# Adding x to the output planes by accumulating DMAs instead of by identity products

## The diff under test

The four loads of x into the planes and all 16 identity products go. Every plane now has its base or its sum without x written to SBUF by ScalarE, and GpSimd then issues, for each pair of planes, a transfer that reads 512 KB of x in DRAM and adds it to the pair in place (`add_x`). For planes 8 to 15 it waits for the copied bases and runs ahead of the mix, in GpSimd's program before the making of `mix_block`; for planes 0 to 7 it waits for `first_out` and stands behind it, and the stores of these planes wait for it. `KEPT` goes: all 8 planes of the second half have a base made ahead, and VectorE adds all 8. TensorE gets 20 pairs of transposes that follow the last 20 steps of chain 0, and 20 steps in place of 8 ahead of the end of chain 1.

```diff
@@ -49,8 +49,7 @@
 QUARTERS, QUARTER = 4, P // 4
 PLANES = TILES * QUARTERS
 GROUP_PLANES = PLANES // GROUPS
-KEPT = 2
-ADDED = GROUP_PLANES + KEPT
+PAIRS = PLANES // 2
 
 
 
@@ -63,7 +62,7 @@
 TURN_TILE, PROJECT_TILE = {10: 0, 16: 1, 24: 2}, {14: 0, 18: 1}
 CONSTANTS_AT = 6
 BY_PRODUCT = 2
-WARM_BLOCKS, WARM_STEPS, WARM_END = 18, 8, 12
+WARM_BLOCKS, FIRST_WARM_STEPS, WARM_STEPS, WARM_END = 18, 20, 20, 12
 WARM_UP = 40
 
 ALONE_STEPS = 81
@@ -190,7 +189,7 @@
         w_in = [sem(f"w_in{i}") for i in range(RING)]
         x_in = [sem(f"x_in{i}") for i in range(PASS_UNITS)]
         base_in, wall_in, wb_in = sem("base_in"), sem("wall_in"), sem("wb_in")
-        planes_in = [sem(f"planes_in{t}") for t in range(TILES)]
+        x_added = [sem(f"x_added{p}") for p in range(PAIRS)]
         cond_grouped = sem("cond_grouped")
         ident_zero, ident_ready = sem("ident_zero"), sem("ident_ready")
         minus_ready, masks_ready = sem("minus_ready"), sem("masks_ready")
@@ -223,7 +222,7 @@
         mix_block_ready = sem("mix_block_ready")
         late_block_ready = sem("late_block_ready")
         mixed = sem("mixed")
-        first_out, kept_out, added_out = sem("first_out"), sem("kept_out"), sem("added_out")
+        first_out, added_out = sem("first_out"), sem("added_out")
         stored = sem("stored")
 
         block = ctx.enter_context(nc.Block())
@@ -261,12 +260,6 @@
             sp.dma_start(wall_last[:], wall[:, LAST * STREAM_CHUNKS:, :]
                          ).then_inc(wall_last_in, 16)
             sp.dma_start(base_sb[:], base.to_broadcast([P, NLOGIT + 1])).then_inc(base_in, 16)
-
-            sp.wait_ge(acc_done, STREAMS * TILES)
-            for t in range(TILES):
-                sp.dma_start(planes[:, t * QUARTERS:(t + 1) * QUARTERS, :],
-                             xr[t, :, :].rearrange("p (q c) -> p q c", c=C)
-                             ).then_inc(planes_in[t], 16)
 
             for j in range(LAST, -1, -1):
                 if j == LAST:
@@ -279,14 +272,11 @@
                                  rows[q * QUARTER:(q + 1) * QUARTER, :, :]
                                  ).then_inc(cond_grouped, 16)
             for n in range(0, GROUP_PLANES, 2):
-                sp.wait_ge(first_out, n + 2)
+                sp.wait_ge(x_added[n // 2], 16)
                 sp.dma_start(out[n // 2, :, :].rearrange("p (e c) -> p e c", c=C),
                              planes[:, n:n + 2, :]).then_inc(stored, 16)
             for n in range(GROUP_PLANES, PLANES):
-                if n < ADDED:
-                    sp.wait_ge(kept_out, n - GROUP_PLANES + 1)
-                else:
-                    sp.wait_ge(added_out, n + 1 - ADDED)
+                sp.wait_ge(added_out, n + 1 - GROUP_PLANES)
                 sp.dma_start(out[n // 2, :, n % 2 * C:(n % 2 + 1) * C], planes[:, n, :]
                              ).then_inc(stored, 16)
             sp.wait_ge(stored, (GROUP_PLANES // 2 + GROUP_PLANES) * 16)
@@ -317,6 +307,18 @@
                     w_raw[:, unit % RING, :], None, wt,
                     bass.IndirectOffsetOnAxis(ap=row_of[:, unit:unit + 1], axis=0)
                 ).then_inc(w_in[unit % RING], 16)
+
+            def add_x(pair, done, count):
+
+                pool.wait_ge(done, count)
+                t, q = divmod(2 * pair, QUARTERS)
+                nc.gpsimd.dma_start(
+                    planes[:, 2 * pair:2 * pair + 2, :],
+                    xr[t, :, q * C:(q + 2) * C].rearrange("p (q c) -> p q c", c=C),
+                    accum_op=ALU.add).then_inc(x_added[pair], 16)
+
+            for pair in range(GROUP_PLANES // 2, PAIRS):
+                add_x(pair, base_ready, 2 * pair + 2 - GROUP_PLANES)
 
             tt = nc.gpsimd.tensor_tensor
             pool.wait_ge(rows_turned, JOBS)
@@ -336,6 +338,8 @@
                 for q in range(0, QUARTERS, 2):
                     block_of(tt, mix_block, t, first_own, slice(q, q + 2)
                              ).then_inc(mix_block_ready, 1)
+            for pair in range(GROUP_PLANES // 2):
+                add_x(pair, first_out, 2 * pair + 2)
 
         @block.scalar
         def _(act):
@@ -509,8 +513,9 @@
                                      ).then_inc(y_copied, 1)
 
             def copy_base(n):
-                act.wait_ge(base_summed, n - ADDED + 1)
-                nc.scalar.activation(planes[:, n, :], turn_ps[(n - ADDED) % 2][:], ACT.Copy
+                m = n - GROUP_PLANES
+                act.wait_ge(base_summed, m + 1)
+                nc.scalar.activation(planes[:, n, :], turn_ps[m % 2][:], ACT.Copy
                                      ).then_inc(base_ready, 1)
 
             def copy_spread():
@@ -524,11 +529,6 @@
                 act.wait_ge(mixed, n + 1)
                 nc.scalar.activation(planes[:, n, :], mix_bank[n % len(mix_bank)][:], ACT.Copy
                                      ).then_inc(first_out, 1)
-
-            def copy_kept_out(n):
-                act.wait_ge(mixed, n + 1)
-                nc.scalar.activation(planes[:, n, :], mix_bank[n % len(mix_bank)][:], ACT.Copy
-                                     ).then_inc(kept_out, 1)
 
             for u in range(PASS_UNITS):
                 x_high(u)
@@ -598,13 +598,11 @@
             pre_low(3)
             copy_y(2)
             copy_y(3)
-            for n in range(ADDED, PLANES):
+            for n in range(GROUP_PLANES, PLANES):
                 copy_base(n)
             copy_spread()
             for n in range(GROUP_PLANES):
                 copy_first_out(n)
-            for n in range(GROUP_PLANES, ADDED):
-                copy_kept_out(n)
 
         @block.vector
         def _(dve):
@@ -855,7 +853,7 @@
 
             def add_base(n):
                 dve.wait_ge(mixed, n + 1)
-                dve.wait_ge(base_ready, n - ADDED + 1)
+                dve.wait_ge(x_added[n // 2], 16)
                 tt(planes[:, n, :], mix_bank[n % len(mix_bank)][:], planes[:, n, :], ALU.add
                    ).then_inc(added_out, 1)
 
@@ -1029,11 +1027,8 @@
                 t = n // QUARTERS
                 pe.wait_ge(y_block_ready, (t + 1) * STREAMS)
                 pe.wait_ge(y_copied, t + 1)
-                pe.wait_ge(planes_in[t], 16)
-                nc.tensor.matmul(bank[:], y_block[:, t, n % QUARTERS, :], y_sb[:, t, :],
-                                 start=True, stop=False)
-                return nc.tensor.matmul(bank[:], ident[:], planes[:, n, :], start=False,
-                                        stop=whole)
+                return nc.tensor.matmul(bank[:], y_block[:, t, n % QUARTERS, :], y_sb[:, t, :],
+                                        start=True, stop=whole)
 
             def begin(n):
 
@@ -1042,7 +1037,7 @@
                 sum_base(n, mix_bank[n % len(mix_bank)], False)
 
             def base_of(n):
-                m = n - ADDED
+                m = n - GROUP_PLANES
                 if m >= 2:
                     pe.wait_ge(base_ready, m - 1)
                 else:
@@ -1073,13 +1068,11 @@
                 bank, before = mix_bank[n % len(mix_bank)], n - len(mix_bank)
                 m, pair = n - GROUP_PLANES, (n - GROUP_PLANES) // (QUARTERS // 2)
                 t, q = divmod(m, QUARTERS)
-                if n >= ADDED and before < GROUP_PLANES:
-                    pe.wait_ge(first_out, before + 1)
-                elif n >= ADDED:
-                    pe.wait_ge(kept_out, before - GROUP_PLANES + 1)
+                if before >= GROUP_PLANES:
+                    pe.wait_ge(added_out, before - GROUP_PLANES + 1)
                 pe.wait_ge(late_block_ready, pair + 1)
                 nc.tensor.matmul(bank[:], late_block[:, t, q, :], rows_of(n),
-                                 start=(n >= ADDED), stop=True).then_inc(mixed, 1)
+                                 start=True, stop=True).then_inc(mixed, 1)
 
             def keep_warm(number, bank):
                 for _ in range(number):
@@ -1174,11 +1167,14 @@
             for n in range(2, len(mix_bank) - 2):
                 begin(n)
             branch(GROUP_TILES + 1)
-            for n in range(ADDED, PLANES):
+            for n in range(GROUP_PLANES, PLANES):
                 base_of(n)
-            pe.wait_ge(base_ready, PLANES - ADDED)
+            pe.wait_ge(base_ready, PLANES - GROUP_PLANES)
             begin(len(mix_bank) - 2)
             begin(len(mix_bank) - 1)
+            for left in range(FIRST_WARM_STEPS, 0, -1):
+                pe.wait_ge(chain_step[0], CHAIN - left)
+                keep_warm(2, logit_ps)
             spread_matrix(0)
             pe.wait_ge(spread_copied, 1)
             keep_warm(WARM_BLOCKS, logit_ps)
@@ -1187,8 +1183,6 @@
                 if n >= len(mix_bank):
                     begin(n)
                 mix_first(n)
-            for n in range(GROUP_PLANES, ADDED):
-                begin(n)
 
             pe.wait_ge(first_out, GROUP_PLANES)
             for left in range(WARM_STEPS, 0, -1):
```

## What the kernel has to compute

```python
# per batch item: x is 512 x 2048, four streams of C = 512 channels
cond  = x @ weight[adapter].T                       # 512 x 2048
norm  = cond * rsqrt(mean(cond * cond) + eps)
H_res = sinkhorn(norm @ W_res.T + base)             # 4 x 4 per token, 50 iterations
H_pre, H_post = softmax(norm @ W_pre.T + ..), softmax(norm @ W_post.T + ..)
H_res = (1 - g) * I + g * H_res
y     = (sum over j of H_pre[j] * cond[j]) @ W_branch        # 512 x 512
out   = x + (H_res mixed over the streams of cond) + (H_post spread of y)
```

## Baseline

| what | value |
|---|---|
| median of the timed executions | 293.07 us (291.69, 293.07, 311.05) |
| the profiled execution's own time | 292.12 us |
| its span on the slowest core, core 4 | 290.1 us (cores: 286.0 to 290.1 us) |
| busy on core 4 | PE 278.3, DVE 159.4, ACT 107.1, POOL 42.1 us |
| granted TensorE clock, mean of a core | 0.988 to 1.000 |

### Its profile

How to read it: one execution, slowest core, us unless ns; L and a number is a source line. 1 busy time by engine, 2 the same in 40 slices (tenths; PEclk the granted TensorE clock), 3 DMA queues, 4 the chain that set the end, 5 groups by cost and what they waited for, 6 DMA issues and landing times.

```text
span 290.1 us, 3736 instructions; the slowest of 8 cores (286.0 to 290.1 us)
## 1 busy us (share of the span) xinstructions
PE 278.3 (96%) x1280; PEld 215.9 (74%) x1280; DVE 159.4 (55%) x733; ACT 107.1 (37%) x192; POOL 42.1 (15%) x48
## 2 busy tenths in 40 slices
PE   7579999999999999999999999999999999999995
PEld 7457888888887888888888778887898955445472
DVE  0348637453341027324009301686899999998855
ACT  1355627181250064232047413173537603314210
POOL 4134614312111211211120000000000000004000
PEclk9998999999999999999999999999999999999999
DMA  2898994422332242233222000000994991001507
GB/s 72 233 315 259 320 331 171 146 73 72 108 111 72 72 133 89 72 111 106 75 72 72 0 2 0 0 2 1 296 339 92 215 203 21 0 1 72 219 23 266
DMA packets 9570, 35.10 MB, mean 121 GB/s; under 512 B 1616, under 2 KB 1744, under 8 KB 8400
## 3 DMA queue, kind: packets, MB, share of 16 engines
q1 hardware_dynamic: 4944, 18.09, 21.0%
q0 software_dynamic: 4608, 16.78, 17.5%
HBM read 26.47 MB, written 4.19 MB: 106 GB/s over the span
## 4 chain that ended last, share of the span: by engine, by line
PE 90%; DMA 6%; ACT 2%; DVE 1%; issue 0%; DVEq 0%
PE acc L912 57%; PE turn_ps L1002 5%; PE turn_ps L1022 4%; PE acc L1107 3%; PE turn_ps L1033 2%; PE turn_ps L1035 2%; DMA w_raw<-wt,row_of 2%; DMA x_raw<-xt 2%; PE acc L1033 2%; PE acc L1035 2%; PE acc L1081 2%; PE acc L1067 2%; PE acc L942 1%; DMA ids_sb<-ids 1%; PE acc L1086 1%; PE logit_ps L948 1%
## 5 line engine op out<-in xcount | busy, mean ns | idle before, releaser
L912 PE MATMUL acc<-x_hi,w_hi 128*128 128x512 f32 x176 | 68.6, 390 | 0.0
L912 PE MATMUL acc<-x_hi,w_lo 128*128 128x512 f32 x176 | 68.5, 389 | 0.0
L912 PE MATMUL acc<-x_lo,w_hi 128*128 128x512 f32 x176 | 68.5, 389 | 0.0
L628 DVE TENSOR_TENSOR w_lo<-w_raw,w_hi 128x1024 fp32r<-128x1024 f32 x32 | 38.7, 1222 | 53.8 <-ACT w_hi L360 50.8
L316 POOL DMA_INDIRECT w_raw<-wt,row_of x32 | 38.0, 1188 | 112.4 <-PE acc L912 91.9
L912 PEld LDWEIGHTS acc<-x_hi,w_hi 128*128 128x128 f32 x176 | 33.0, 188 | 7.5
L912 PEld LDWEIGHTS acc<-x_hi,w_lo 128*128 128x128 f32 x176 | 33.0, 188 | 7.0
L912 PEld LDWEIGHTS acc<-x_lo,w_hi 128*128 128x128 f32 x176 | 33.0, 188 | 7.0
L360 ACT ACTIVATE w_hi<-w_raw 128x1024 fp32r<-128x1024 f32 x31 | 32.1, 1050 | 9.0 <-DMA w_raw<-wt,row_of 9.0
L912 PE MATMUL acc<-w_hi,x_hi 128*128 128x512 f32 x64 | 25.6, 400 | 0.0
L912 PE MATMUL acc<-w_hi,x_lo 128*128 128x512 f32 x64 | 25.0, 391 | 0.0
(11 more groups left out here) (164 smaller groups left out, 356.9 us busy)
## 6 DMA issues: line engine op xcount, KB each, us to landing
x_raw<-xt SPq DMA_DIRECT2D x8, 512.0 KB, 7.4
planes<-xr SPq DMA_DIRECT2D x4, 1024.0 KB, 10.3
grouped<-cond_rows SPq DMA_DIRECT2D x12, 256.0 KB, 5.9
out<-planes SPq DMA_DIRECT2D x4, 512.0 KB, 2.8
out<-planes SPq DMA_DIRECT2D x8, 256.0 KB, 2.0
wb_raw<-wb SPq DMA_DIRECT2D x1, 1024.0 KB, 11.0
grouped<-cond_last SPq DMA_DIRECT2D x4, 256.0 KB, 15.3
w_raw<-wt,row_of POOLq DMA_INDIRECT x32, 4.2
```

Source lines behind the costliest of these rows:

```text
L628: tt(w_lo[:, slot, :, :], w_raw[:, slot, :].rearrange("p (k c) -> p k c", k=UNIT_CHUNKS), w_hi[:, slot, :, :].bitcast(F32), ALU.subtract). ...
L912: mm = nc.tensor.matmul(acc[part][:], halves[a][:, cut], whole[b], start=(chunk == 0 and m == 0), stop=(chunk == CHUNKS - 1 and m == 2))
```

## Forecast, written ahead of the run

The prediction took VectorE's chain 1 to bound the end, so removing about 14 us of TensorE work and adding hidden transfers summed to about zero, up to 1.5 us more: 293.2 us, 8 times in 10 between 291.2 and 297.0.

## Measured

The kernel now needs 1.2% more time.

| | before | after |
|---|---|---|
| median of all timed executions | 292.38 us (290.22 to 311.19, 6) | 294.98 us (294.34 to 315.56, 6) |
| ratio | | 1.0115, 95% interval 1.0081 to 1.0149 |

The change makes the kernel slower by 1.15%, about 3.4 us of 292.4. In some executions of either kernel, the profiled one of after among them (cores 2 to 5), cores run at a granted clock of 0.88 to 0.90 and the time is some 20 us longer, so ratios and the times of the experiments are those of the other executions, and all rows of after are those of core 1 (span 291.0 us, clock 0.985), beside core 1 of before (288.4 us, 0.998).

A forecast was written before the change was run, and what follows sets the result against it.

The forecast's parts named there:

- the end waits for VectorE's chain 1: Last third: the end waits for VectorE's chain 1, last step at 277.21 us, not for TensorE; no step gets shorter.
- 14 us of TensorE work: Ahead of chain 1's end: 16 identity products, 0.86 us each, leave TensorE and become idle time there.
- The two more additions of VectorE: Second half's mixes: two additional VectorE additions, 0.69 us each, fit into the 0.86 us between mixes.
- The premise: VectorE sets the pace of the last third: 90% busy or more in every slice from about 218 us on.
- the spread for chain 0 would come about a microsecond earlier: End of first half: spread may move from 260.18 to about 259 us, which nothing waits for.
- The sum of about zero: Whole kernel: work taken off TensorE wins nothing at the end, with up to 1.5 us more if idle TensorE loses clock.
- the term for the new transfers: First half's last addition: issued near 271 us, 4.2 us plus a 2.8 us store, stored near 279 us, before 282 us.
- the rival that named them: First half's additions: 7 us or more of queue each, delaying second half's stores; about 300 us; slower overall given 0.16.
- The strongest way to a slower end: Four additions from 265 us end at 293 us or later, second half's stores behind them in SyncE's order; about 300 us.
- an idle TensorE could lose clock: Ahead of chain 1's end: idle TensorE loses clock and the 20 warm steps lag the chain, up to 1.5 us more.

## Looking back

### Why the prediction missed its sum and held its range

- That the end waits for VectorE's chain 1, so that 14 us of TensorE work ahead of it win nothing, held. With the identity products gone the last addition starts 9.8 to 9.9 us behind the last step of chain 1, and before it was 9.8 to 10.0 us. The two more additions of VectorE cost nothing there either. The premise was read too widely: VectorE is 90% busy in every slice only until about 261 us, then 80 to 90%, and 50 to 60% from about 275 us on, around the chain's end. That the spread for chain 0 would come about a microsecond earlier did not hold: on the same core it started at 258.85 us where it was 258.43 us, behind the 20 new pairs of transposes, which TensorE began at 254.48 us and did for 4.5 us.
- The sum of about zero (293.2 us, from 293.07 us measured before) did not hold: the kernel became slower by 1.15% (1.0081 to 1.0149), about 3.4 us. The step that failed is the term for the new transfers. It took 4.2 us to landing, the figure of the indirect loads, for the last accumulating transfer of the first half, issued near 271 us, and had it stored near 279 us (271, 4.2 and 2.8 make 278), ahead of the second half's stores. The transfer was issued at 271.10 us and landed at about 282 us, 10.9 us later.
- That the result lay in the range all the same (291.2 to 297.0 us) is owed to the range's width: no term of the sum stood for 3 us of dearer transfers, and the rival that named them put the time at about 300 us.
- **The main cause** is the time that accumulating transfers take of the DMA engines. Where only they ran, the engines were full (share 1.03) at 205 GB/s; stores filled them at 337 to 391 GB/s. By the busy time of GpSimd's queue an addition of 512 KB took 2.8 to 3.0 us of the engines and a plain load of the same bytes 1.5 to 1.6 us. The four additions of the first half take 10 to 12 us of the engines (an estimate, 2.6 to 3.0 us each) from 267 us on, and 4.2 MB of stores come on top, so the engines, half idle there before (0.46 to 0.48 at 269 to 273 us), are full nearly to the end (share 0.90 or more in every 2 us from 267 to 289 us but for 0.58 at 281 to 283 us), and the span ends 6.0 to 6.6 us after the last addition starts, where it was 3.1 to 3.6 us. With plain loads of the same bytes after the same waits the ratio was 1.0019 (0.9993 to 1.0045), and with the additions of the first half taken out (their x again by identity products) the stretch from the last addition to the end fell to 3.1 to 3.8 us.
- The Trainium skill (Collectives: The Full Stack, "The bandwidth ceiling: the fold count and why AG ≠ RS ≠ AR") says of the ReduceScatter collective that it is slower than AllGather's plain copies since its add reads two sources, not since the addition costs cycles, and gives a measured ratio of 1.93. The case differs (a ring of four ranks there, transfers within one core here), but the trace has a ratio of like size: 1.8 (371 GB/s of stores to 205 GB/s of additions, and 2.8 us to 1.55 us of the queue on core 1). What within the engines makes it no run here shows.
- The strongest way to a slower end was near to the mechanism, additions that are dear and hold up the stores, with a size too large: 7 us of the queue each and 300 us in all. It was 2.6 to 3.0 us each. It also put the harm on the stores standing behind one another in SyncE's order. In the change that was not it: with the second half's stores issued by ScalarE the ratio stayed at 1.0137 (1.0087 to 1.0188). Freed stores only share engines that are already full: the pause of about 0.8 us at 281 to 283 us was filled, and a 256 KB store took 5.0 us in place of 3.6 us. The order can still cost: with the additions of the first half alone and the warm transposes of before, the last addition landed 13.2 us after its issue on one core, and the engines were busy for only 0.59, 0.46 and 0.35 of the time from 281 to 287 us, with the second half's stores waiting behind it.
- That an idle TensorE could lose clock and its warm steps lag behind the chain, up to 1.5 us, did not occur at the end of the change on the cores at hand: the granted clock of core 1 is 1.00 in every stretch from 247 to 289 us. The lag did show in the two runs with the same program on TensorE: with the second half's stores issued by ScalarE the last addition came 10.6 us behind the chain on three cores, and with plain loads on four, where it was 9.8 to 9.9 us on the others, so the change may have it on some cores too. The clock did fall ahead of the end, off the path (0.69 at 240 to 244 us, after an idle time of 3.91 us), and in variants with the additions of the second half alone: with 8 warm steps in place of 20, TensorE waited 3.75 to 5.37 us, the clock fell to 0.50 (on one core at 278 to 282 us), and the last addition came 11.4 to 13.8 us behind the chain on seven cores; the eighth kept its clock after 3.75 us and had 9.8 us. With 20 steps that TensorE reached late, the last addition came 10.8 to 11.5 us behind.

### What to carry to other kernels

An addition put into a DMA is not free because no compute engine does it: price it by the busy share of the DMA engines per byte, and count all that the engines carry between its issue and the end. It belongs where the engines idle: the four of the second half ran from 249 to 262 us with no other transfer beside them and cost nothing that shows, the four ahead of the last stores cost about 3 us. When work leaves an engine that wasn't the limit, look at which stretch the replacement falls into, and when a queue's order seems to hold things up, see first whether the engines behind it are full.

### What the runs showed of the hardware that was not expected

- An accumulating transfer of 512 KB from DRAM to SBUF took 2.6 us of all DMA engines by a window that such transfers filled (205 GB/s at a share of 1.03) and 2.8 to 3.0 us by the busy time of its queue, a plain load of the same shape 1.5 to 1.6 us; stores ran at 337 to 391 GB/s. GpSimd spent 0.86 to 0.98 us to issue one, and 0.53 to 0.58 us for a plain load of the same shape.
- The first movement came late: of the addition issued at 265.09 us on core 1, the windows up to 267 us show a DMA share of 0.02. A plain load was no earlier: issued at 267.18 us on core 3, with a share of 0.00 up to 269 us.
- An addition can take long on engines that are not full: one landed 13.2 us after its issue while their share was 0.35 to 0.59 (281 to 287 us). Why stays open.
